# Cross attention: chunk 1 of the probabilities transposed by VectorE blocks and transfers, as chunks 0 and 2 are

## The edit

Chunks 0, 1 and 2 of each batch go by blocks and transfers, chunk 3 alone by TensorE. `probs_m` has two buffers, and each of the four quarters a semaphore of its own. The block transposes of a chunk come behind the masks of the next chunk. Two heads share a reciprocal. The products with V move: chunk 0 behind the next queries' first half, chunk 1 into the next step behind the values, chunks 2 and 3 behind the next keys' first half; the splitting of their results (`attn_hi`, `attn_lo`) moves with them. Some other ScalarE work is reordered.

```diff
+MOVES = 3
-        probs_m = sb("probs_m", [P, GROUPS, HPC * TILES * TILES * DK])
+        probs_m = sb("probs_m", [P, 2, GROUPS, HPC * TILES * TILES * DK])
-        moved = sem("moved")
+        moved = [sem(f"moved{a}") for a in range(GROUPS)]
+        def move_of(g):
+            return g // DC * MOVES + g % DC
...
                 def move(g):
-                    need(sp, attended, g - 1)
+                    i = move_of(g)
+                    if i >= 2:
+                        sp.wait_ge(attended, (i - 2) // MOVES * DC + (i - 2) % MOVES + 1)
                     for a in range(GROUPS):
                         settle(sp)
-                        sp.wait_ge(turned, g // 2 * GROUPS + a + 1)
+                        sp.wait_ge(turned, i * GROUPS + a + 1)
                         for j in range(GROUPS):
-                            sp.dma_start(probs_m[a * DK:(a + 1) * DK, j, :],
-                                         blocks[j * DK:(j + 1) * DK, a, :]).then_inc(moved, 16)
+                            sp.dma_start(probs_m[a * DK:(a + 1) * DK, i % 2, j, :],
+                                         blocks[j * DK:(j + 1) * DK, a, :]).then_inc(moved[a], 16)
...
-                for g in range(0, BATCH * DC, 2):
-                    move(g)
+                for g in range(BATCH * DC):
+                    if g % DC < MOVES:
+                        move(g)
...
# ScalarE
+                    if tail:
+                        attn_hi(g - 4)
+                        attn_hi(g - 3)
                     if heads:
                         exponents(h + 3)
...
+                    if heads:
+                        for r in range(3):
+                            exponents(h + HPC + r)
                     if tail:
                         attn_hi(g - 2)
                         attn_hi(g - 1)
-                    if heads:
-                        for r in range(3):
-                            exponents(h + HPC + r)
...
-                        if heads:
-                            turned_out(g + 1, r)
...
-                        attn_hi(g)
-                        attn_hi(g + 1)
...
# VectorE
                 def invert(g):
                     r = g % RING
-                    dve.wait_ge(exped, g + 1)
-                    nc.vector.reciprocal(row_inv[:, r, :], row_sum[:, r, :]).then_inc(inverted, 1)
+                    dve.wait_ge(exped, g + 2)
+                    nc.vector.reciprocal(row_inv[:, r:r + 2, :], row_sum[:, r:r + 2, :]).then_inc(inverted, 1)
                 def turn(g, a):
                     dve.wait_ge(normed, (g + 1) * HPC)
-                    if a == 0:
-                        need(dve, moved, QUARTERED * (g // 2))
+                    need(dve, moved[a], 16 * GROUPS * move_of(g))
...
                         for r in range(HPC):
                             mask_scores(g * HPC + r)
-                            if r >= 2:
-                                invert(g * HPC + r - 2)
+                        if g % DC:
+                            turn(g - 1, 0)
+                        invert(g * HPC)
+                        if g % DC:
+                            for a in range(1, GROUPS):
+                                turn(g - 1, a)
...
+                    if tail:
+                        attn_lo(g - 4)
+                        attn_lo(g - 3)
                     if proj and n >= 0:
                         normalise_x(n + 1)
                     if heads:
-                        for a in range(GROUPS):
-                            turn(g, a)
                         scores(g + 1)
...
-                        for a in range(GROUPS):
-                            turn(g + 2, a)
                         scores(g + 3)
                     if tail:
                         moments_x2(n - 1)
-                    if heads:
-                        attn_lo(g)
-                        attn_lo(g + 1)
...
# TensorE
                     if tail:
+                        attend(g - 3)
                         probs_turn(g - 1, 1)
...
-                    if tail:
-                        attend(g - 2)
-                        attend(g - 1)
                     if heads:
                         score(g + 1)
...
                         keys(n + 1, 0)
                         keys(n + 1, 1)
+                    if tail:
+                        attend(g - 2)
+                        attend(g - 1)
+                    if proj:
                         keys(n + 1, 2)
...
                                 outputs(n - 1, t, half)
-                            if heads:
-                                probs_turn(g + 1, t * HALVES + half)
-                    if heads:
-                        attend(g)
-                        attend(g + 1)
+                    if heads:
                         score(g + 3)
                     if proj:
                         queries(n + 1, 0)
                         queries(n + 1, 1)
+                    if heads:
+                        attend(g)
```

More of the change, by code:

```diff
@@ L380, in scale @@
                     r = g % RING
-                    pool.wait_ge(inverted, g + 1)
+                    pool.wait_ge(inverted, g // 2 + 1)
                     settle(pool)
@@ L403, in step @@
                         if has(n):
-                            for r in range(2 if c == 3 else 3):
+                            for r in range(2):
                                 scale(g + r)
@@ L410, in step @@
                         if has(n):
-                            for r in range(2 if c == 3 else 3, HPC):
+                            for r in range(2, HPC):
                                 scale(g + r)
@@ L462, in turned_out @@
                 def turned_out(g, r):
-                    act.wait_ge(pe_turned, g // 2 * HPC + r + 1)
+                    act.wait_ge(pe_turned, g // DC * HPC + r + 1)
                     if r == 0:
-                        need(act, attended, g - 1)
+                        need(act, attended, g - DC + 1)
                     nc.scalar.copy(probs_t[:, r, :, :], scores_ps[r][:, :, :]).then_inc(pe_copied, 1)
@@ L567, in step @@
                         nc.scalar.activation(weight_exp[:, :, :], fall[:, :, :], ACT.Exp).then_inc(weight_exped, 1)
+                    if proj:
+                        qk_out(0, n + 1, 0, bank_b)
                     if heads:
@@ L571, in step @@
                     if proj:
-                        qk_out(0, n + 1, 0, bank_b)
                         qk_out(0, n + 1, 1, bank_c)
@@ L646, in mask_scores @@
                     chunk = g // HPC - 2
[L647 to L650, removed]
+                    if chunk % DC == DC - 1:
+                        need(dve, pe_turned, chunk // DC * HPC + g % HPC + 1)
+                    elif chunk >= 0:
+                        dve.wait_ge(turned, (move_of(chunk) + 1) * GROUPS)
                     settle(dve)
@@ L807, in step @@
                         moments_x(n + 1)
-                    if heads:
-                        invert(g * HPC + 2)
                     if has(n - 3):
@@ L812, in step @@
                     if heads:
-                        invert(g * HPC + 3)
+                        invert(g * HPC + 2)
+                    if tail:
+                        attn_lo(g - 4)
+                        attn_lo(g - 3)
                     if proj and n >= 0:
@@ L825, in step @@
                         attn_lo(g - 1)
-                    if heads:
-                        invert(g * HPC + HPC + 2)
                     if proj and n >= 0:
@@ L830, in step @@
                     if heads:
-                        invert(g * HPC + HPC + 3)
+                        invert(g * HPC + HPC + 2)
                     if heads:
@@ L838, in step @@
                         x2_out(n - 1, 0)
-                    if heads:
-                        invert(g * HPC + 2 * HPC + 2)
                     if late:
@@ L843, in step @@
                     if heads:
-                        invert(g * HPC + 2 * HPC + 3)
+                        invert(g * HPC + 2 * HPC + 2)
                     if tail:
@@ L853, in step @@
                         moments_x2(n - 1)
-                    if heads:
-                        attn_lo(g)
-                        attn_lo(g + 1)
-                        invert(g * HPC + 3 * HPC + 2)
                     if late:
@@ L860, in step @@
                     if heads:
-                        invert(g * HPC + 3 * HPC + 3)
+                        invert(g * HPC + 3 * HPC + 2)
                     if tail:
@@ L942, in attend @@
                     b, c = divmod(g, DC)
-                    if g % 2:
-                        pe.wait_ge(pe_copied, (g // 2 + 1) * HPC)
+                    if c == MOVES:
+                        pe.wait_ge(pe_copied, (b + 1) * HPC)
                         of = probs_t[:, :, :, :]
                     else:
-                        pe.wait_ge(moved, QUARTERED * (g // 2 + 1))
+                        for a in range(GROUPS):
```

(9 more changed lines are left out.)

## The computation

```python
x = x + attention(layernorm(x), ctx, ctx, mask)   # q from x, k and v from ctx, softmax, wo
x = x + moe(layernorm(x))                         # gate, top 2 of 8 experts, capacity 2048, silu(a) * g
# in attention:
scores = jnp.einsum('bhqd,bhkd->bhqk', qh, kh) * scale
scores = jnp.where(mask, scores, -1e9)
probs = softmax(scores)
out = jnp.einsum('bhqk,bhkd->bhqd', probs, vh)
```

## Where the time went without the edit

| | |
|---|---|
| Time, median of 3 runs | 2988.07 us (2985.68 to 2992.48) |
| The profiled execution | 2964.95 us, span 2963.1 us |
| TensorE busy over the span | 2824.2 us (95%) |
| VectorE | 1563.0 us (53%) |
| ScalarE | 1401.7 us (47%) |
| GpSimd | 1268.6 us (43%) |

### Its profile

How to read it: one execution, slowest core, us unless ns; L and a number is a source line. 1 busy time by engine, 2 the same in 40 slices (tenths; PEclk the granted TensorE clock), 3 DMA queues, 4 the chain that set the end, 5 groups by cost and what they waited for, 6 DMA issues and landing times.

```text
span 2963.1 us, 53420 instructions
## 1 busy us (share of the span) xinstructions
PE 2824.2 (95%) x17712; PEld 2309.2 (78%) x17712; DVE 1563.0 (53%) x5032; ACT 1401.7 (47%) x3688; POOL 1268.6 (43%) x1918
## 2 busy tenths in 40 slices
PE   6999999999999999985999999999999999999998
PEld 5877777777777777764888888888888888888886
DVE  5878888777788878773233333242333332423331
ACT  5767777667667767663223233232232332323321
POOL 5667677667677777652222222222221212121201
PEclk9999999999999999997999999999999999999999
DMA  4343433333433333324433343433443434343312
GB/s 148 105 95 103 115 111 107 106 92 103 115 105 110 103 94 106 104 76 151 82 96 82 89 90 89 82 97 82 98 83 89 91 89 83 96 85 96 71 37 29
DMA packets 214728, 280.59 MB, mean 95 GB/s; under 512 B 38464, under 2 KB 126528, under 8 KB 212928
## 3 DMA queue, kind: packets, MB, share of 16 engines
q1 hardware_dynamic: 151392, 143.84, 18.6%
q0 software_dynamic: 32768, 67.26, 12.4%
q10 hardware_dynamic: 30304, 66.07, 6.5%
HBM read 109.53 MB, written 67.90 MB: 60 GB/s over the span
## 4 chain that ended last, share of the span: by engine, by line
PE 52%; DMA 1%; issue 0%; ACT 0%; POOL 0%; DVE 0%; SPq 0%; POOLq 0%
PE a_ps L1481 18%; PE g_ps L1481 17%; PE y_ps L1496 17%; DMA fc_raw<-in_c_fc 0%; DMA out<-y,recs 0%; DMA xg<-xn_rows,lists 0%; POOL xg L1274 0%; DMA lists<-table 0%; ACT fc_hi L1337 0%; POOL out L1322 0%; ACT L1377 0%; DVE hidden L1444 0%; ACT y L1393 0%; ACT act_part L1377 0%; SPq L1216 0%
## 5 line engine op out<-in xcount | busy, mean ns | idle before, releaser
L1322 POOL DMA_INDIRECT out<-y,recs x128 | 205.2, 1603 | 1192.2 <-ACT y L1393 847.6
L384 POOL TENSOR_SCALAR probs<-probs,row_inv 128x256 f32<-128x256 f32 x1024 | 502.5, 506 | 334.1 <-DVE row_inv L662 325.7
L484 ACT ACTIVATE probs<-probs,low 128x256 f32<-128x256 f32 x1024 | 510.7, 502 | 242.6 <-DVE low L653 173.6
L1444 DVE TENSOR_TENSOR hidden<-act_part,g_ps 128x512 f32<-128x512 f32 x192 | 132.1, 688 | 896.9 <-ACT act_part L1377 884.1
L653 DVE CUSTOM_DVE_ANT_0 probs<-scores_ps,mask_add,row_any 128x256 f32<-128x256 f32 x1024 | 430.5, 476 | 103.6 <-remote 66.3
L1481 PE MATMUL a_ps<-xe_hi,fc_hi 128*128 128x512 f32 x768 | 300.8, 392 | 5.5 <-DVE hidden L1444 2.8
L1481 PE MATMUL a_ps<-xe_hi,fc_lo 128*128 128x512 f32 x768 | 300.5, 391 | 0.0
L1481 PE MATMUL a_ps<-xe_lo,fc_hi 128*128 128x512 f32 x768 | 300.2, 391 | 0.0
L1496 PE MATMUL y_ps<-pj_hi,ht_hi 128*128 128x512 f32 x768 | 299.5, 390 | 0.7
L1481 PE MATMUL g_ps<-xe_hi,fc_hi 128*128 128x512 f32 x768 | 299.2, 390 | 0.0
L1481 PE MATMUL g_ps<-xe_lo,fc_hi 128*128 128x512 f32 x768 | 299.0, 389 | 0.0
(11 more groups left out here) (179 smaller groups left out, 6540.3 us busy)
## 6 DMA issues: line engine op xcount, KB each, us to landing
probs_m<-blocks SPq DMA_DIRECT2D x1024, 64.0 KB
x_quarters<-xg SPq DMA_DIRECT2D x496, 64.0 KB
fc_raw<-in_c_fc SPq DMA_DIRECT2D x24, 1024.0 KB, 5.7
out<-x_xn ACTq DMA_DIRECT2D x32, 512.0 KB, 2.8
xn_rows<-x_xn ACTq DMA_DIRECT2D x32, 512.0 KB
cin<-in_ctx_t ACTq DMA_DIRECT2D x31, 512.0 KB, 5.8
xin<-in_x ACTq DMA_DIRECT2D x31, 512.0 KB, 4.2
pj_raw<-in_c_proj SPq DMA_DIRECT2D x8, 1536.0 KB, 6.6
```

The costliest lines, as they stand in the source:

```text
L384: last = nc.gpsimd.tensor_scalar(probs[:, r, t, :], probs[:, r, t, :], row_inv[:, r, t:t + 1], 1.0, ALU.mult, ALU.mult)
L484: last = nc.scalar.activation(probs[:, r, t, :], probs[:, r, t, :], ACT.Exp, scale=-1.0, bias=low[:, r, t:t + 1], accum_out=row_sum[:, r, ...
L1322: nc.gpsimd.indirect_dma_start(out=out[:, :], out_offset=bass.IndirectOffsetOnAxis(ap=recs[:, i * CT + t, 0:1].bitcast(U32), axis=0), in_= ...
L1444: nc.vector.tensor_tensor(hidden[:, m % 2, :], act_part[:, m % 2, :], g_ps[m % 2][:, :], ALU.mult).then_inc(gated, 1)
```

## Measured

The edit cost 6.1% of the run time.

The changed kernel took 3178.63 us (median of 9 runs) against 2990.46 us (10 runs of the kernel before beside it): a ratio of 1.0613, with a 95% interval from 1.0596 to 1.0631. It is slower by 188 us. One of the nine runs took 5469.86 us; the ratio is taken without it.

A forecast was written before the change was run, and what follows sets the result against it. TensorE was taken to bound the attention stage, busy 1096.73 of 1150 us. The sum was 2988 less 77 us for removed transposes, with about a third given back: 2937 us, between 2906 and 2975.

The forecast's parts named there:

- when a transfer must be finished: Attention stage: transfers rise by half, and each has most of the next chunk, or more, before its product with V.
- TensorE's saved work as time saved: Attention stage: 512 fewer TensorE transposes at 0.151 us each take off 77 us, 2.4 us a batch.
- VectorE's work: Attention stage: four more block transposes, 2.7 us, against eight fewer reciprocals, 1.3 us; 32 us a batch become about 33.
- The transposes' wait for GpSimd: VectorE's block transposes, now behind the next chunk's masks: their 26.3 us of waiting for GpSimd should vanish.
- The way to the slower side: Longer VectorE order delays masks or attended rows' low parts; TensorE waits 2.7 us or more a batch: 2997 us; slower 0.11.
- the paired reciprocals: GpSimd in the attention stage: it waits 275.3 us for reciprocals already, and pairing them makes it wait longer; no size given.

## Afterwards

### Why the prediction was wrong

The prediction was 2937 us, between 2906 and 2975, faster by about 50 us; the kernel took 3178.63 us.

**The main cause: VectorE's block transposes wait for the transfers of the chunk before, and TensorE waits for VectorE.** With three chunks in a row on one queue, the 16 transfers of a chunk take 10.6 to 11.2 us to issue, the block transposes of chunks 1 and 2 start 10.9 and 9.7 us behind those of the chunk before, and there is one buffer for transposed blocks. VectorE waited 3.5 us a batch for transfers between the masks of chunk 2 and those of the next batch, so the next masks came late, and TensorE stood 5.4 us a batch in front of the transposes of chunk 3, which need them. With a buffer of its own for chunk 1's blocks, all else as changed, the kernel took 3019.82 us, 1.0179 of the kernel before instead of 1.0613: about 70% of the loss.

**The step that failed: when a transfer must be finished.** The prediction said that each transfer has most of the next chunk, or more, before its product with V. That held: TensorE waited 0.0 us for transfers in front of its products with V. But it looked only at the reader of what a transfer writes. The first to need the end of a transfer is the next chunk's block transpose, which writes the buffer that the transfer reads. Before the change 19.2 and 21.3 us lay between the block transposes of one chunk and of the next that used the buffer (means of the timeline); after it 10.9 and 9.7 us, and only then 26.5. Nothing was counted for this wait.

**The second step that failed: TensorE's saved work as time saved.** The sum took 77 us off, 2.4 us a batch, because TensorE was busy for 95% of the stage. That was too much to begin with. The busy time of the transposes overlaps that of the output products among which they stood: the 24 output products of a batch took 6.75 us from the first start to the last before the change, with twelve of the 16 transposes among them, and 5.46 us after. So 16 transposes cost about 1.7 us a batch, some 55 us in all (an estimate from these timelines). And even that did not become time. The transposes stood between the scores of chunk 2 and those of chunk 3, in the part of the batch from the masks of chunk 2 to the next batch's masks. This part took 18.77 us before the change and 18.56 us with two buffers, where VectorE stands idle for only 1.3 us of it. TensorE now gets through it sooner and waits at its end. With two buffers it waited 2.5 us a batch, and with 2.35 us of dummy products (products that nobody reads) put there the kernel was not slower but faster, 1.0076 against 1.0179.

**What waiting does to the clock was not in the sum.** After a wait of 4.19 us TensorE ran at a granted clock of 0.54 over 6 us, and its 512-column products took 0.63 us where they had taken 0.40 us ahead of the wait. The Trainium skill, in "TensorE: Matmul & The Clock Gate", section "Part 1: The HAM clock gate", says that the clock has a half and a full state and that the array's recent activity decides; the trace agrees with these lengths. In the attention stage TensorE was busy for 39.5 us a batch, against 38.6 before the change, with less work to do. Dummy products that kept TensorE busy gave back 0.6 per cent of the time before the change with one buffer for blocks and 1.0 with two.

**What was right.** VectorE's work came out as forecast, about 33 us a batch (813.01 of 1150 us, times 47.04). The transposes' wait for GpSimd all but vanished, 26.3 to 2.9 us. The way to the slower side was named: VectorE's longer order delays the masks, and TensorE waits 2.7 us or more a batch. TensorE did wait for the masks, 5.4 us a batch, but the way was priced at 2997 us, and the order alone was not the reason: with the block transposes put back ahead of the next chunk's masks and all else as changed, the kernel took 3164.99 us, 1.0667 of the kernel before, and with the new order kept and the second buffer it took 1.0179. GpSimd did wait longer for the paired reciprocals, 12.2 us a batch after 9.7.

**What stays open.** A loss of 0.76 per cent remains with two buffers and the clock held up. The stretch from the masks of chunk 0 to those of chunk 2 is then 22.67 us against 21.72 before, and one more product with V stands in it on TensorE. In that kernel VectorE also waits there for ScalarE's part of the split of the attended rows, 43.4 us in the window from 100 to 1250 us where it did not wait before, and for the exponentials 105.0 us against 52.6. None of these was tried as the reason. Nor were the paired reciprocals tried alone. Whether the 0.62 us of a transfer's issue go by transfer or by byte was not tried either, and why some issues take longer the traces do not tell.

### What to carry to other kernels

When work moves to transfers, follow the buffer that they read from to its next writer, and set the time of issuing them all (here about 11 us for 16) against the distance between two such writes; the reader of the result may have slack while the next writer has none. Work taken off the busiest engine is worth nothing in a part of the loop whose end another engine sets: look for the stretch in which it will arrive early and wait. Where TensorE must wait regularly, what it loses afterwards at the lower clock belongs in the sum.

### What was not expected of the hardware

The issue of plain transfers on one queue can be the limit: 0.62 us for each 64 KB, 106 GB/s, with the DMA engines 0.43 busy, while in another stretch they moved 266 GB/s. The packets of one transfer were through in 0.45 us. The Trainium skill, in "DMA: Bandwidth & Descriptors", section "Issuing engines are not separate DMA queues", says that the time a sequencer takes to start a transfer is usually small beside the transfer; for these transfers the trace shows otherwise, and the measurement decides.

With two buffers for blocks, waits of TensorE of almost the same length, 2.4 to 2.7 us, came with a lower clock in 16 of 28 batches and not in the others: one batch took 42.44 us with a granted clock of 0.95, another 41.06 us with 1.00. And work that nobody reads made the kernel faster twice, from 1.0613 to 1.0550 of the kernel before and, with two buffers, from 1.0179 to 1.0076.
